# Rounding the FFN's hidden values on ScalarE and VectorE instead of VectorE and GpSimd, and another layout of the transposed probabilities

**Profile.** How to read it: one execution, slowest core, us unless ns; L and a number is a source line. 1 busy time by engine, 2 the same in 40 slices (tenths; PEclk the granted TensorE clock), 3 DMA queues, 4 the chain that set the end, 5 groups by cost and what they waited for, 6 DMA issues and landing times. The chain is left out here.

```text
span 1412.8 us, 24164 instructions
## 1 busy us (share of the span) xinstructions
PE 1061.6 (75%) x7237; PEld 429.2 (30%) x7254; DVE 1166.0 (83%) x1523; ACT 1058.1 (75%) x1637; POOL 645.1 (46%) x457
## 2 busy tenths in 40 slices
PE   4999994676767777777777776777777745978775
PEld 2445552122223232222222222322322312333332
DVE  2888788788888888888888888888888836999997
ACT  1233332899999999999999999999999935555453
POOL 0000000645855755756558557555675541444443
PEclk9999996557576566565675665656656666999998
DMA  4111100799899999988999898888899958000000
GB/s 158 43 45 45 45 15 0 168 181 182 175 198 182 175 181 185 182 173 175 189 183 177 187 179 177 180 176 185 174 177 185 193 97 297 1 30 1 30 30 30
DMA packets 560076, 190.18 MB, mean 135 GB/s; under 512 B 535984, under 2 KB 542128, under 8 KB 560048
## 3 DMA queue, kind: packets, MB, share of 16 engines
q1 hardware_dynamic: 551152, 163.88, 57.5%
q0 software_dynamic: 7936, 23.08, 6.0%
q10 hardware_dynamic: 960, 2.88, 0.5%
HBM read 40.89 MB, written 14.68 MB: 39 GB/s over the span
## 5 line engine op out<-in xcount | busy, mean ns | idle before, releaser
L764 DVE TENSOR_TENSOR_SCAN running<-scores,copies 128x1024 f32<-128x1024 f32 x256 | 586.0, 2289 | 108.7 <-PE scores L684 88.9
L684 PE MATMUL scores<-k3T,q3T 96*128 96x512 bf16 x1026 | 443.9, 556 | 229.8 <-ACT prob L824 206.1
L824 ACT ACTIVATE prob<-copies,bias,qs_act 128x1024 uint16<-128x1024 f32 x256 | 321.4, 1255 | 24.1 <-DVE bias L771 22.5
L824 ACT ACTIVATE prob<-scores,bias,qs_act 128x1024 uint16<-128x1024 f32 x256 | 308.2, 1204 | 0.0
L811 ACT COPY copies<-scores 128x1024 f32<-128x1024 f32 x256 | 259.6, 1014 | 25.7 <-PE scores L684 23.0
L684 PEld LDWEIGHTS scores<-k3T,q3T 96*128 96x128 bf16 x1026 | 72.4, 108 | 517.4 <-ACT prob L824 305.8
L1027 POOL TENSOR_TENSOR hid<-summed,sig 128x512 bf16<-128x512 f32 x64 | 90.0, 1406 | 153.5 <-DVE summed L1010 153.5
L605 PE MATMUL pv<-probT,vint 128*32 128x128 f16 x4096 | 118.9, 281 | 9.2 <-DMA probT<-prob 9.2
L553 POOL DMA_DIRECT2D w_in<-in_L_ffn_w_gating_dram x32 | 17.5, 547 | 223.1 <-DMA bp<-in_L_xattn_bp_dram 214.9
L605 PEld LDWEIGHTS pv<-probT,vint 128*32 128x32 f16 x4096 | 85.4, 124 | 98.1 <-issue 72.5
L560 POOL TENSOR_SCALAR w_sig<-w_in 128x768 f32<-128x768 f32 x32 | 88.9, 2779 | 49.5 <-DMA x_scratch<-x 43.2
(11 more groups left out here) (116 smaller groups left out, 1539.0 us busy)
## 6 DMA issues: line engine op xcount, KB each, us to landing
w_in<-in_L_ffn_w_gating_dram POOLq DMA_DIRECT2D x32, 256.0 KB, 4.9
ctx_in<-in_ctx_dram SPq DMA_DIRECT2D x16, 256.0 KB, 2.7
x_in<-in_x_dram SPq DMA_DIRECT2D x16, 256.0 KB, 2.8
w_in<-in_L_ffn_w_linear_dram POOLq DMA_DIRECT2D x32, 128.0 KB, 4.9
probT<-prob SPq DMA_TRANSPOSE x256, 4.3
wg_scratch<-w_out POOLq DMA_DIRECT2D x32, 128.0 KB, 4.2
xres<-in_x_dram SPq DMA_DIRECT2D x16, 256.0 KB, 3.4
x_scratch<-x POOLq DMA_DIRECT2D x16, 256.0 KB, 2.8
```

What stands on the lines that cost most here:

```text
L684: last = nc.tensor.matmul(ps[:, slot, u * BANK:(u + 1) * BANK], q3T[0:PARTS * HD, h, :], k3T[0:PARTS * HD, h, half * HALF + u * BANK:half ...
L764: nc.vector.tensor_tensor_scan(running[:, :], ps[:, 1 + h % 2, :], copies[:, h % 2, :], -3.0e38, ALU.max, ALU.max).then_inc(s_max, 1)
L824: nc.scalar.activation(prob[:, h % PBUF, half * HALF:(half + 1) * HALF], src, ACT.Exp, bias=bias[:, h % 4:h % 4 + 1], scale=qs_act[:, h:h ...
```

**Starting point.**

| | before |
|---|---|
| time, median of 3 runs | 1419.59 us (1418.95 to 1423.93) |
| the profiled execution: its time, its span | 1414.4 us, 1412.8 us |
| busy: PE, DVE, ACT, POOL | 1061.6, 1166.0, 1058.1, 645.1 us |
| FFN: 64 products on DVE (L1001) | 26.8 us, 418 ns each |
| FFN: 64 first rounding steps on DVE (L1004) | 78.5 us, 1226 ns each |
| FFN: 64 third steps on DVE, the addition (L1010) | 44.3 us, 692 ns each |
| FFN: 64 subtractions on POOL (L1027) | 90.0 us, 1406 ns each |
| FFN: 16 output additions on DVE (L993) | 16.6 us, 1085 ns each |
| FFN: copies on ACT of gate (L949) and up (L952), 64 each | 37.6 and 37.5 us, 587 and 586 ns each |
| FFN: 16 output copies on ACT (L941), table load on ACT (L954) | 8.2 us, 600 ns each; 1283 ns |
| waits for a transposed tile in attention, 340 to 1130 us | PEld 20.1 us in 28 |

**Reference program.**

```python
def _qdot(x, w, out_dtype=BF16):
    return jnp.dot(x.astype(E4M3), w.astype(E4M3), preferred_element_type=out_dtype)
ff_gate = _qdot(x, w_gating[0])
gate_value = jax.nn.gelu(ff_gate)
ff1 = _qdot(x, w_gating[1])
activations = gate_value * ff1
outputs = _qdot(activations, w_linear)
...
x = x + _L0_xattn_ref(_layernorm(x, axis=-1), ctx_2048, ...)
x = x + _L0_ffn_ref(_layernorm(x, axis=-1), L0_ffn_w_gating, L0_ffn_w_linear)
```

**Patch.** The rounding's magnitude is now made by one ScalarE instruction, |product| x 2^20 as bf16 (`magnitude`), and VectorE does the rest in two fused instructions, max with the least number and add, then max and subtract (`round_product`). The second gives minus the rounded value, which the output's subtraction takes into account. Both are issued one slice late: slice n - 1 is rounded while slice n is in work. GpSimd has no work in the FFN, and the linear product runs LAG = 4 slices behind instead of 3. In attention the dimensions of `probT` are swapped, so that the transposed tile of one head is contiguous in each partition.

```diff
--- before.py
+++ after.py
@@ -447,7 +447,7 @@
         sb = lambda name, shape, dt: ctx.enter_context(nc.sbuf_tensor(name, shape, dt))
         sem = lambda name: ctx.enter_context(nc.semaphore(name))
         prob = sb("prob", [P, PBUF, T], U16)
-        probT = sb("probT", [P, 2, NT, GROUP, P], FP16)
+        probT = sb("probT", [P, 2, GROUP, NT, P], FP16)
         q3T = sb("q3T", [P, H, P], BF16)
         Wp = sb("Wp", [P, DC, D], FP32)
         bp = sb("bp", [P, D], FP32)
@@ -514,7 +514,7 @@
                     carry(sp, s_passed)
                     wait(sp, s_pv, t * NG + g - 1)
                     carry(sp, s_passed)
-                    sp.dma_start_transpose(probT[:, g % 2, :, j, :], probh[:, j, :]).then_inc(s_probT[j], 16)
+                    sp.dma_start_transpose(probT[:, g % 2, j, :, :], probh[:, j, :]).then_inc(s_probT[j], 16)
 
                 def body(t, first):
                     for h in range(H):
@@ -604,7 +604,7 @@
                         for j in range(GROUP):
                             last = nc.tensor.matmul(pv[j * HD:(j + 1) * HD, 0:P],
                                                     vint[:, kb, g * P + j * HD:g * P + (j + 1) * HD],
-                                                    probT[:, g % 2, kb, j, :], start=(kb == 0),
+                                                    probT[:, g % 2, j, kb, :], start=(kb == 0),
                                                     stop=(kb == NT - 1), skip_group_check=True)
                     if c == 3:
                         last.then_inc(s_pv, 1)
@@ -848,7 +848,7 @@
     TT = TC // P
     HT = F // P
     PIECES = HT // 4
-    LAG = 3
+    LAG = 4
     HID_BUFFERS = 6
 
     def linear_at(h):
@@ -873,8 +873,8 @@
         gelu = sb("gelu", [P, 2, TC], BF16)
         up = sb("up", [P, 2, TC], BF16)
         act_b = sb("act_b", [P, 2, TC], BF16)
-        sig = sb("sig", [P, 3, TC], FP32)
-        summed = sb("summed", [P, 3, TC], FP32)
+        shifted = sb("shifted", [P, 2, TC], BF16)
+        summed = sb("summed", [P, 2, TC], FP32)
         hid = sb("hid", [P, HID_BUFFERS, TC], BF16)
         ob = sb("ob", [P, TT, D], BF16)
         of = sb("of", [P, TT, D], FP32)
@@ -889,7 +889,7 @@
                                              sem("y_rounded"), sem("y_bf16"))
         s_g, s_u, s_o = sem("gate_in_psum"), sem("up_in_psum"), sem("out_in_psum")
         s_gate, s_gelu, s_up, s_prod = sem("gate_bf16"), sem("gelu_done"), sem("up_bf16"), sem("product_done")
-        s_sig, s_sum, s_hid = sem("sigma_done"), sem("sum_done"), sem("hidden_ready")
+        s_abs, s_sum, s_hid = sem("abs_shifted"), sem("sum_done"), sem("hidden_ready")
         s_ob, s_of, s_store = sem("out_bf16"), sem("out_ready"), sem("out_stored")
         s_lin = sem("hidden_used")
 
@@ -940,6 +940,12 @@
                         wait(act, s_of, (c - 1) * TT + a + 1)
                         nc.scalar.copy(ob[:, a, :], ps_o[a][:, :]).then_inc(s_ob, 1)
 
+                def magnitude(n, b):
+
+                    act.wait_ge(s_prod, n + 1)
+                    wait(act, s_hid, n - 1)
+                    nc.scalar.activation(shifted[:, b, :], act_b[:, b, :], ACT.Abs, scale=E4M3_SHIFT).then_inc(s_abs, 1)
+
                 def body(c, first):
                     for h in range(HT):
                         n = c * HT + h
@@ -950,6 +956,8 @@
                         act.wait_ge(s_u, n + 1)
                         wait(act, s_prod, n - 1)
                         nc.scalar.copy(up[:, b, :], ps_u[b][:, :]).then_inc(s_up, 1)
+                        if not (first and h == 0):
+                            magnitude(n - 1, 1 - b)
                         act.wait_ge(s_gate, n + 1)
                         nc.scalar.activation(gelu[:, b, :], gate[:, b, :], ACT.Gelu_apprx_tanh).then_inc(s_gelu, 1)
                         if first and h < NC - 1:
@@ -960,6 +968,7 @@
                 body(1, False)
                 with act.Fori(2, NC) as c:
                     body(c, False)
+                magnitude(NC * HT - 1, (HT - 1) % 2)
                 outputs(NC - 1)
 
             @block.vector
@@ -990,43 +999,36 @@
                         dve.wait_ge(s_ob, c * TT + a + 1)
                         if a == 0:
                             wait(dve, s_store, c * 16)
-                        nc.vector.tensor_tensor(of[:, a, :], ob[:, a, :], x1[:, c * TT + a, :], ALU.add).then_inc(s_of, 1)
+                        nc.vector.tensor_tensor(of[:, a, :], x1[:, c * TT + a, :], ob[:, a, :], ALU.subtract).then_inc(s_of, 1)
+
+                def round_product(n, b):
+
+                    dve.wait_ge(s_abs, n + 1)
+                    nc.vector.scalar_tensor_tensor(out=summed[:, b, :], in0=shifted[:, b, :], scalar=E4M3_LEAST,
+                                                   in1=act_b[:, b, :], op0=ALU.max, op1=ALU.add).then_inc(s_sum, 1)
+                    dve.wait_ge(s_sum, n + 1)
+                    wait(dve, s_lin, n - HID_BUFFERS + 1)
+                    nc.vector.scalar_tensor_tensor(out=hid[:, n % HID_BUFFERS, :], in0=shifted[:, b, :], scalar=E4M3_LEAST,
+                                                   in1=summed[:, b, :], op0=ALU.max, op1=ALU.subtract).then_inc(s_hid, 1)
 
                 def body(c, first):
                     for h in range(HT):
                         n = c * HT + h
                         b = h % 2
+                        if n > 0:
+                            round_product(n - 1, 1 - b)
                         dve.wait_ge(s_up, n + 1)
                         dve.wait_ge(s_gelu, n + 1)
                         nc.vector.tensor_tensor(act_b[:, b, :], gelu[:, b, :], up[:, b, :], ALU.mult).then_inc(s_prod, 1)
-                        dve.wait_ge(s_prod, n + 1)
-                        wait(dve, s_hid, n - 1)
-                        nc.vector.tensor_scalar(sig[:, b, :], act_b[:, b, :], -E4M3_SHIFT, E4M3_LEAST,
-                                                ALU.mult, ALU.max).then_inc(s_sig, 1)
-                        dve.wait_ge(s_sig, 2 * n + 1)
-                        nc.vector.scalar_tensor_tensor(out=sig[:, b, :], in0=act_b[:, b, :], scalar=E4M3_SHIFT,
-                                                       in1=sig[:, b, :], op0=ALU.mult, op1=ALU.max).then_inc(s_sig, 1)
-                        dve.wait_ge(s_sig, 2 * n + 2)
-                        nc.vector.tensor_tensor(summed[:, b, :], act_b[:, b, :], sig[:, b, :], ALU.add).then_inc(s_sum, 1)
                         if first and h < NC - 2:
                             layer_norm(h + 2)
                         if h in (LAG + 1, LAG + 2) and not first:
                             outputs(c - 1, h - LAG - 1)
                 for c in range(NC):
                     body(c, c == 0)
+                round_product(NC * HT - 1, (HT - 1) % 2)
                 for part in range(2):
                     outputs(NC - 1, part)
-
-            @block.gpsimd
-            def _(pool):
-                def body(c):
-                    for h in range(HT):
-                        n = c * HT + h
-                        pool.wait_ge(s_sum, n + 1)
-                        wait(pool, s_lin, n - HID_BUFFERS + 1)
-                        nc.gpsimd.tensor_tensor(hid[:, n % HID_BUFFERS, :], summed[:, h % 2, :], sig[:, h % 2, :], ALU.subtract).then_inc(s_hid, 1)
-                for c in range(NC):
-                    body(c)
 
             @block.tensor
             def _(pe):
```

**Estimate beforehand.** ScalarE was taken to bound attention, VectorE the old FFN, TensorE and the ScalarE-VectorE loop together the new one. Less 38 and 5 us, plus some 4, net about 39: 1381 us, between 1371 and 1392.

**After the run.** The kernel now needs 3.4% less time.

The changed kernel takes 1371.12 us (median of 5, 1370.62 to 1377.18) against 1421.33 us for the kernel before (median of 5). The ratio is 0.9657, with a 95% interval from 0.9638 to 0.9676: about 50 us less. The forecast was 1381 us, between 1371 and 1392; it started from 1419.59 us, the median of the first three runs of the kernel before, and took 39 us off.

A forecast was written before the change was run, and what follows sets the result against it.

The forecast's parts named there:

- The mechanism: FFN: VectorE, without gaps and stretched by GpSimd's work, sets the pace; relieving it shortens each slice from 3.20 to about 2.6 us.
- the period of a slice: FFN, one 128-wide slice of the hidden layer, 64 in all: from 3.20 to about 2.6 us.
- The sum of 39 us: Whole kernel: net gain of about 39 us, from 38 and 5 us less in the FFN, some 4 us more, attention 0.
- GpSimd's work stretched VectorE's: FFN: VectorE's first rounding step took 0.43 us with GpSimd idle and 1.37 us beside its subtraction.
- the loop of magnitude, two fused steps and product: FFN, ScalarE and VectorE, to the next magnitude: 0.6 + 0.69 + 0.69 + 0.42 + about 0.2, 2.6 us, binding together with TensorE.
- the 0.2 allowed for: FFN, per slice: about 0.2 us of handing over between the ScalarE and VectorE instructions.
- The 64 periods: FFN: each slice goes from 3.20 to about 2.6 us, 0.6 x 64 = 38 us less.
- the output additions: FFN, VectorE: 16 additions of 1.09 us lose their stretching, perhaps 0.35 each, 5 us less.
- the loop's slips: FFN: the tight loop slips where ScalarE copies the four output tiles (2 us per chunk), some 4 us more.
- The other side: FFN, ScalarE: without a shared table set, two 1.28 us loads per slice, 164 us, about 1545 us; unlikely; slower: 0.03.
- The forecast of no effect: Attention: the per-head layout may change the DMA's time but nothing that ScalarE waits on; counted as 0.

**Why the prediction was right, and where its sum was short.**

**The cause.** The main cause of the 50 us is that VectorE no longer sets the pace of the FFN. The FFN works through 64 slices of the hidden layer, 16 to each of four chunks of tokens. VectorE needed 3.20 us for each slice; now a slice takes 2.59 us, in which TensorE has no gap. From the first gate product to the last store the FFN went from 230.5 to 183.5 us. With the new FFN and the old layout of the transposed probabilities the kernel took 1372.3 us, against 1371.1 for the whole change; with the new layout alone it took 1421.7 us beside 1419.2 for the kernel before. The mechanism and the period of a slice (forecast 2.6 us) were right. The sum of 39 us was short by a fifth, and that 1371.12 us still lies inside the range, which began at 1371, is luck: the runs of the changed kernel go from 1370.62 to 1377.18 us.

**Two parts of it.** First, GpSimd's work stretched VectorE's. The prediction read this from two rows: the first rounding step took 0.43 us while GpSimd was idle and 1.37 us beside its subtraction. It is now shown in both directions. With the subtraction moved onto VectorE, one instruction more per slice, the kernel took 1404.1 us, 15 less than before, and the step took 0.427 us. With a GpSimd subtraction added to the changed kernel, for which nothing waits, it took 1437.9 us, 67 more, and VectorE's product went from 0.418 to 1.472 us. Second, the remaining 32 us of the FFN (215.8 us with the subtraction on VectorE, 183.5 in the changed kernel) come from VectorE having three instructions (1.80 us) instead of the five that it would have without GpSimd, with the magnitude made on ScalarE, which had room (with it, ScalarE is busy 34.3 of 40 us in the middle of the FFN). This split goes in that order of steps; it is not a property of each part alone, and what the rounding one slice late gives by itself was not tested. Running the linear product three slices behind instead of four left the time at 1371.8 us. The Trainium skill, SBUF — State Buffer, section "Who interferes with whom", says that VectorE and GpSimd share a pair of ports as an exclusive lock, that a VectorE instruction in a two-port mode, or one with two SBUF inputs beside a GpSimd instruction that reads SBUF, contends for it, and that the order of issue decides who blocks. The traces agree that the later one is held: a VectorE instruction that begins during GpSimd's subtraction ends after it, an instruction of 0.42 or 0.43 us 0.28 us after, an output addition of 0.69 us 0.55 us after.

**The bound afterwards.** The prediction said that TensorE and the loop of magnitude, two fused steps and product would bind together at about 2.6 us. That both bind was right, but the loop by itself runs at 2.45 us, since its four instructions add up to 2.43 us and handing over costs about 0.02 us in all, not the 0.2 allowed for. It reaches TensorE's pace only because it slips at each chunk, while ScalarE copies the four output tiles and VectorE adds them. With one matmul in twelve left out the time stayed at 1370.0 us, and a chunk took 41.62 instead of 41.75 us.

**The term that was mis-sized.** The FFN gave 47.0 us where the sum had 39. The 64 periods give 64 x 0.61 = 39.0 us, as forecast (38). The other terms were the output additions, 5 us less for losing their stretching, and 4 us more for the loop's slips. Measured, a chunk of the kernel before cost 53.81 us, 2.6 more than 16 x 3.20, because the additions sat on the engine that set the pace: 7.8 us over the three boundaries between chunks. In the changed kernel a chunk costs 41.75 us, 0.3 more than 16 x 2.59: 0.9 us over the three. So the two terms together gave 6.9 us, not 1. The additions did not only lose their stretching: they left the path altogether. And the slips, 2.35 us per chunk of the loop, cost at most the 0.3, because the loop's lead of 16 x 0.14 = 2.2 us over TensorE makes up for nearly all of them. The remaining 1 us lies at the start and the end.

**The other side.** The risk named was a table load at each switch between absolute value and GELU on ScalarE. It did not come: the changed trace has one table load of 1.28 us for the GELU, and the magnitude takes 0.634 us. The Trainium skill, ScalarE: Activation LUTs, section "Table sets: the hidden batching unit", says that cheap functions, the absolute value among them, are in every set; the trace agrees.

**The layout.** The forecast of no effect held to what can be measured: the transposes land after 4.3 us with either layout, and ScalarE is busy 212.5 of 220 us in attention before and 210.0 after. Alone the new layout gave a ratio of 1.0023 (1.0005 to 1.0041); with the new FFN it did not show. Whether it costs 2 us or nothing stays open. So does the last 1 to 3 us between the 50 us of the two medians and the FFN's 47: the times of one kernel scatter by that much and more.

**What to carry to other kernels.**

Look at how long one VectorE instruction takes while GpSimd is idle and while it works: where the same instruction shows both 0.43 and 1.37 us, work moved to GpSimd is paid for on VectorE, and even moving it back can be a gain. When the engine that sets the pace is relieved, count also what occasional work (here the output additions) cost on it, for that leaves the path too. And two engines can be tied at the new pace: after this change, leaving out one matmul in twelve (56 of 0.216 us, 12 us of TensorE's work) brought at most 2 or 3 us. When two traces are compared between marks, check that the marks stand at the same point of the work: the output copies had moved by one slice.

**What was not expected of the hardware.**

The hold-up works both ways. GpSimd's subtraction of 128x512 took 1.26 us with VectorE idle (at the end of the kernel before), 1.38 us when it began during VectorE's product, and 1.71 us when it began 0.11 us into a fused step of 0.69 us. And VectorE's 0.42 us product, whose operands are all bf16 in SBUF, is held as fully as the one-input step of before: 1.472 us in the mean of 64. The fused steps stayed at 0.69 us in that run, but none of them began while GpSimd was at work, so what they would do behind it is not shown.

The output additions of the kernel before show both directions at once:

```profile
1257.45 2.35 DVE L993 TENSOR_TENSOR of<-ob,x1c 128x512 f32<-128x512 bf16 x2
...
1257.61 1.64 POOL L1027 TENSOR_TENSOR hid<-summed,sig 128x512 bf16<-128x512 f32 x1 [1.81 <-DVE summed L1010]
...
1260.17 0.43 DVE L1004 TENSOR_SCALAR sig<-act_b 128x512 f32<-128x512 bf16 x1
```

and all 16 of them (least, median and most in ns):

```profile
L993 DVE TENSOR_TENSOR of<-ob,x1c x16: 684/685/1753, 1257.4 to 1407.4; 128x512 f32<-128x512 bf16 x16
```

The first addition of the pair begins 0.16 us ahead of GpSimd's subtraction, takes 0.68 us, and holds the subtraction up to 1.64 us. The second begins behind it, takes 1.75 us and ends 0.55 us after it (1259.80 against 1259.25). So the mean of 1.085 us is a mixture: 10 of the 16 additions took about 0.69 us and 6 took 1.75. The rounding step that follows finds GpSimd done and takes 0.43 us, so each pair with a stretched addition saves one stretched step, and a boundary between chunks cost 2.6 us and not the 4.3 that four additions of 1.085 add up to.
